# Magnitudes for the fp8 rounding of the down stage held in PSUM, its start reordered, block maxima and one gather moved in gate-up

### What does this kernel compute?

```python
def _fp8_block_qdq(v):
    vb = v.reshape(*lead, C // BLK, BLK)                      # BLK = 16
    s = jnp.maximum(jnp.max(jnp.abs(vb), -1, keepdims=True) / 448.0, 1e-08)
    q = (vb / s).astype(jnp.float8_e4m3fn).astype(jnp.float32) * s
def _quant_act(x2d, reorder_index, select_num):               # select_num = 128
    g = jnp.maximum(jnp.max(jnp.abs(x2d)) / (448.0 * 6.0), 1e-08)
    xr = (x2d / g)[:, reorder_index]
    normal = _fp8_block_qdq(xr[:, :n]); outl = xr[:, n:]
    q1 = _fp8_block_qdq(outl); q2 = _fp8_block_qdq(outl - q1)
    return jnp.concatenate([normal, q1, q2], axis=1), g
A, g = _quant_act(x2, ri_in, 128)
h = silu(A @ Wg.T * g) * (A @ Wu.T * g)
Am, gm = _quant_act(h, ri_mid, 128)
y = Am @ Wd.T * gm
```

### What was edited?

The down stage's magnitudes are now made by ScalarE (absolute value times a constant) straight from h into a PSUM area of three banks (MG), where the outliers' temporaries live as well; VectorE's rounding takes the larger of the magnitude and a least value, and its exponent mask is gone for the full tile. The outliers' rescaling and adding move from GpSimd to VectorE, so GpSimd multiplies 1248 columns in place of 1376. The transposes have one PSUM area (HT) in place of two. At the stage's start VectorE divides tile 0 itself. In gate-up the block maxima of a tile are taken after the first chunk of the next tile, and the second gather is issued after GpSimd's first steps.

```diff
@@ -28,6 +28,10 @@
 ROUND_FP8 = 1.5 * 2.0 ** 20
 ROUND_FP8_LEAST = ROUND_FP8 * 2.0 ** -6
 W_TOP = 16.0
+
+
+MAG_SCALE = 2.0 ** 20 * (1 - 2.0 ** -8)
+MAG_LEAST = 1.5 * 2.0 ** -6
 
 
 class Chain:
@@ -196,15 +200,23 @@
 
 
         hA = [XG[:, i * HID:(i + 1) * HID] for i in range(2)]
-        hm = [XG[:, (2 + i) * HID:(3 + i) * HID] for i in range(2)]
         ATW = IT * P
         ht_hi = [qa_all[:, i * ATW // 2:(i + 1) * ATW // 2].bitcast(F16) for i in range(2)]
         ht_lo = [mixed[:, i * ATW // 2:(i + 1) * ATW // 2].bitcast(F16) for i in range(2)]
         y_out = [GT[:, i * N:(i + 1) * N] for i in range(2)]
-        h_tmp = XG[:, 4 * HID:4 * HID + 2 * SELECT + 2 * SELECT // BLK]
+        OUT_N = SELECT // BLK
+        NORMAL = HID - SELECT
+
+        MG = PS[:, 3:6, :].rearrange("p b c -> p (b c)")
+        o_q = MG[:, HID:HID + SELECT]
+        o_r, o_m = MG[:, 0:SELECT], MG[:, SELECT:2 * SELECT]
+        o_top, o_inv = MG[:, 2 * SELECT:2 * SELECT + OUT_N], MG[:, 2 * SELECT + OUT_N:2 * SELECT + 2 * OUT_N]
+        o_t = XG[:, 2 * HID:2 * HID + SELECT]
+        o_s, o_rs = (XG[:, 2 * HID + SELECT + i * OUT_N:2 * HID + SELECT + (i + 1) * OUT_N] for i in range(2))
+        HT = PS[:, 0:3, :].rearrange("p b c -> p (b c)")
 
         RCP = (NT - 1) * TOK
-        assert 4 * HID + 2 * SELECT + 2 * SELECT // BLK <= RCP and HB <= P
+        assert 2 * HID + SELECT + 2 * OUT_N <= RCP and HB <= P and HID + SELECT <= 3 * 512
 
         small_loaded = sem("small_loaded")
         x_loaded = sem("x_loaded")
@@ -305,13 +317,11 @@
         h_round_steps = sem("h_round_steps")
         h_outlier_steps = sem("h_outlier_steps")
         h_divided = [sem(f"h_divided{i}") for i in range(2)]
-        h_exponents = [sem(f"h_exponents{i}") for i in range(2)]
-        h_constants = [sem(f"h_constants{i}") for i in range(2)]
+        h_magnitudes = sem("h_magnitudes")
         h_rounded = [sem(f"h_rounded{i}") for i in range(2)]
         h_outliers = [sem(f"h_outliers{i}") for i in range(2)]
         h_rescaled = [sem(f"h_rescaled{i}") for i in range(2)]
         h_scales = sem("h_scales")
-        h_quantised = [sem(f"h_quantised{i}") for i in range(2)]
         h_transposed = [sem(f"h_transposed{i}") for i in range(2)]
         h_upper = [sem(f"h_upper{i}") for i in range(2)]
         h_lower_ready = [sem(f"h_lower_ready{i}") for i in range(2)]
@@ -579,23 +589,27 @@
                 nc.gpsimd.tensor_tensor(A[:, N - SELECT:N], A[:, N - SELECT:N], qa[1][:, 0:SELECT],
                                         ALU.add).then_inc(a_quantised[u], 1)
 
+            def gate_up_tile(ii, u, ahead):
+                i1, u1, a1 = later(ii, u, 1)
+                i3, u3, a3 = later(ii, u, 3)
+                if a1 <= ahead:
+                    times_scale(i1, u1)
+                    add_outliers(i1, u1)
+                if a3 <= ahead:
+                    copy_out(i3, u3)
+
             def gate_up_pass(ii, ahead):
                 for u in range(2):
-                    i1, u1, a1 = later(ii, u, 1)
-                    i3, u3, a3 = later(ii, u, 3)
-                    if a1 <= ahead:
-                        times_scale(i1, u1)
-                        add_outliers(i1, u1)
-                    if a3 <= ahead:
-                        copy_out(i3, u3)
-
-
-            gather_half(1)
+                    gate_up_tile(ii, u, ahead)
+
+
             pool.wait_ge(x_gathered[0], NT * 16)
             times_scale(0, 0)
+            add_outliers(0, 0)
             copy_out(1, 0)
-            add_outliers(0, 0)
-            gate_up_pass(0, 2)
+            gate_up_tile(0, 0, 2)
+            gather_half(1)
+            gate_up_tile(0, 1, 2)
             pool.wait_ge(x_gathered[1], NT * 16)
             with pool.Fori(1, PAIRS - 2) as ii:
                 gate_up_pass(ii, 2)
@@ -613,18 +627,10 @@
 
             def times_scale_h(ii, u):
                 t = ii * 2 + u
-                A = hA[u]
+                A = hA[u][:, 0:NORMAL]
                 since(pool, h_rounded[u], ii + 1)
-                nc.gpsimd.tensor_tensor(blk(A), blk(A), bc(h_blk[:, bass.ds(t * HB, HB)], HB),
+                nc.gpsimd.tensor_tensor(blk(A), blk(A), bc(h_blk[:, bass.ds(t * HB, HB - OUT_N)], HB - OUT_N),
                                         ALU.mult).then_inc(h_rescaled[u], 1)
-
-            def add_outliers_h(ii, u):
-                A = hA[u]
-                since(pool, h_outliers[u], ii + 1)
-                outliers_times_scale(h_tmp, outliers_scaled, TILES + (ii * 2 + u + 1))
-                since(pool, h_rescaled[u], ii + 1)
-                nc.gpsimd.tensor_tensor(A[:, HID - SELECT:HID], A[:, HID - SELECT:HID], h_tmp[:, 0:SELECT],
-                                        ALU.add).then_inc(h_quantised[u], 1)
 
             def final(ii, u):
                 since(pool, y_scaled_ready, ii * 2 + u + 1)
@@ -643,20 +649,15 @@
                         times_scale_h(i2, u2)
                     if a4 <= ahead:
                         over_scale(i4, u4)
-                    if a2 <= ahead:
-                        add_outliers_h(i2, u2)
-
-            pool.wait_ge(h_scales, 1)
-            over_scale(0, 0)
+
             pool.wait_ge(h_scales, 2)
             over_scale(0, 1)
-            over_scale(1, 0)
             pool.wait_ge(h_scales, 3)
             times_scale_h(0, 0)
-            add_outliers_h(0, 0)
+            pool.wait_ge(h_divided[0], 1)
+            over_scale(1, 0)
+            times_scale_h(0, 1)
             over_scale(1, 1)
-            times_scale_h(0, 1)
-            add_outliers_h(0, 1)
             passes_ahead(pool, down_pass)
             final(PAIRS - 1, 1)
 
@@ -961,12 +962,17 @@
                 pe.wait_ge(h_ready[slot], PAIRS * 3)
 
             def h_transpose(ii, u):
-                since(pe, h_quantised[u], ii + 1)
-                since(pe, h_upper[u], ii)
-                since(pe, h_lower_ready[u], ii)
+                since(pe, h_rescaled[u], ii + 1)
+                since(pe, h_outliers[u], ii + 1)
+                if u == 1:
+                    since(pe, h_upper[0], ii + 1)
+                    since(pe, h_lower_ready[0], ii + 1)
+                else:
+                    since(pe, h_upper[1], ii)
+                    since(pe, h_lower_ready[1], ii)
                 for it in range(IT):
                     r = rows(it)
-                    last = nc.tensor.transpose(PS[0:r, 3 * u + it // 4, (it % 4) * P:(it % 4 + 1) * P],
+                    last = nc.tensor.transpose(PS[0:r, it // 4, (it % 4) * P:(it % 4 + 1) * P],
                                                hA[u][:, it * P:it * P + r], ident[:, :])
                 last.then_inc(h_transposed[u], 1)
 
@@ -1212,17 +1218,22 @@
             passes_ahead(act, gate_up_pass)
 
 
-            def h_constant(ii, u):
-                since(act, h_exponents[u], ii + 1)
-                round_constant(hm[u], hm[u]).then_inc(h_constants[u], 1)
+            def h_magnitude(ii, u):
+                t = ii * 2 + u
+                since(act, h_divided[u], ii + 1)
+                if u == 1:
+                    since(act, h_outliers[0], ii + 1)
+                else:
+                    since(act, h_outliers[1], ii)
+                nc.scalar.activation(MG[:, 0:HID], H[:, bass.ds(t * HID, HID)], ACT.Abs,
+                                     scale=MAG_SCALE).then_inc(h_magnitudes, 1)
 
             def h_hi(ii, u):
                 since(act, h_transposed[u], ii + 1)
                 since(act, y_done[u], ii)
-                src = PS[:, 3 * u:3 * u + 3, :].rearrange("p b c -> p (b c)")
                 FULL, r = HID // P * P, rows(IT - 1)
-                nc.scalar.copy(ht_hi[u][:, 0:FULL], src[:, 0:FULL])
-                nc.scalar.copy(ht_hi[u][0:r, FULL:FULL + P], src[0:r, FULL:FULL + P]).then_inc(h_upper[u], 1)
+                nc.scalar.copy(ht_hi[u][:, 0:FULL], HT[:, 0:FULL])
+                nc.scalar.copy(ht_hi[u][0:r, FULL:FULL + P], HT[0:r, FULL:FULL + P]).then_inc(h_upper[u], 1)
 
             def y_scaled(ii, u):
                 since(act, y_done[u], ii + 1)
@@ -1240,11 +1251,12 @@
                     if a1 <= ahead:
                         h_hi(i1, u1)
                     if a3 <= ahead:
-                        h_constant(i3, u3)
-
-            for t in range(3):
-                h_constant(t // 2, t % 2)
+                        h_magnitude(i3, u3)
+
+            h_magnitude(0, 0)
+            h_magnitude(0, 1)
             h_hi(0, 0)
+            h_magnitude(1, 0)
             passes_ahead(act, down_pass)
             y_scaled(PAIRS - 1, 1)
 
@@ -1607,17 +1619,16 @@
                     if a1 <= ahead:
                         round_x(i1, u1)
                     hidden(ii, 3 * u)
+                    if u == 1:
+                        hidden_reciprocals(ii, 0, hidden_max(ii, 0))
+                    elif not (isinstance(ii, int) and ii == 0):
+                        hidden_reciprocals(ii - 1, 1, hidden_max(ii - 1, 1))
                     if a2 <= ahead:
```

(108 more changed lines are left out.)

### Where does the old version spend its time?

The page is one execution under the profiler, slowest core; times in us unless marked ns, Lnnn a source line. Parts: engine busy times, 40 slices in busy tenths (PEclk is TensorE's granted clock), DMA queues, the critical chain, the costliest instruction groups (busy, mean ns, idle before and its releaser), DMA issues.

```text
span 938.6 us, 13660 instructions
## 1 busy us (share of the span) xinstructions
PE 648.7 (69%) x4488; PEld 375.0 (40%) x4488; DVE 690.6 (74%) x1162; ACT 376.7 (40%) x475; POOL 450.2 (48%) x397
## 2 busy tenths in 40 slices
PE   1520378777878776519999898999901776775777
PEld 1520254444545455314454444445401343343333
DVE  0998795565665767935878777787469999999990
ACT  0642478888888888312121211112111221222221
POOL 6845406676766777221211111120036686686761
PEclk9775598999999999758999999999965978988899
DMA  5924711222221211640000000000000011110111
GB/s 180 347 106 165 248 34 42 62 64 60 59 70 48 74 54 45 204 156 1 0 1 0 0 0 0 0 1 23 1 0 0 12 45 34 45 44 12 45 46 57
DMA packets 35828, 55.94 MB, mean 60 GB/s; under 512 B 6240, under 2 KB 20576, under 8 KB 35280
## 3 DMA queue, kind: packets, MB, share of 16 engines
q1 hardware_dynamic: 31648, 37.19, 12.5%
q0 software_dynamic: 4144, 18.29, 5.6%
HBM read 30.94 MB, written 18.22 MB: 52 GB/s over the span
## 4 chain that ended last, share of the span: by engine, by line
DVE 29%; issue 28%; POOL 21%; PE 16%; ACT 3%; DMA 2%; POOLq 1%; DVEq 1%; SPq 0%; ACTq 0%
PE PS L934 10%; POOL H L506 9%; POOL H L611 3%; DVE h_blk L1588 3%; DVE XG L1269 2%; DVE XG L1491 2%; DVE H L1273 2%; POOL qa_all L566 2%; POOL XG L626 2%; DVE XG L1502 2%; DVE w_gu L1305 1%; DVE XG L1663 1%; DVE XG L1662 1%; DVE ln L1597 1%; DVE H L1577 1%
## 5 line engine op out<-in xcount | busy, mean ns | idle before, releaser
L934 PE MATMUL PS<-w_gu,mixed 128*128 128x464 f16 (+1 forms) x1152 | 229.4, 359 | 1.3 <-DVE mixed L1570 1.3
L506 POOL TENSOR_TENSOR H<-H 128x1024 f16<-128x1024 f32 x64 | 136.3, 2132 | 63.6 <-ACT H L1107 63.6
L934 PEld LDWEIGHTS PS<-w_gu,mixed 128*128 128x128 f16 x1152 | 112.8, 98 | 108.2 <-issue 2.3
L981 PE MATMUL PS<-w_down,qa_all 128*128 128x512 f16 (+1 forms) x352 | 114.1, 408 | 0.0
L1357 DVE TENSOR_REDUCE mixed<-PS 128x2 f32<-128x1024 f32 x64 | 78.0, 1219 | 40.9 <-PE PS L753 37.6
L566 POOL TENSOR_TENSOR qa_all<-qa_all,a_blk 128x512 f32<-128x512 f32 x16 | 16.9, 1057 | 177.6 <-DVE qa_all L1491 168.9
L969 PE MATMUL PS<-ident,XG 128*128 128x128 f32 (+1 forms) x176 | 33.9, 365 | 92.7 <-POOL XG L626 92.7
L1185 ACT ACTIVATE mixed<-PS,sc 128x464 f32<-128x464 f32 (+1 forms) x48 | 30.6, 637 | 106.7 <-PE PS L934 106.7
L1101 ACT ACTIVATE H<-PS 128x1024 f32<-128x1024 f32 x64 | 65.6, 1025 | 11.9 <-PE PS L778 10.1
L1577 DVE SCALAR_TENSOR_TENSOR H<-PS,sc,mixed 128x464 f32 (+3 forms) x48 | 33.3, 694 | 50.3 <-ACT mixed L1185 50.1
L981 PE MATMUL PS<-w_down,mixed 128*128 128x512 f16 (+1 forms) x176 | 69.9, 397 | 0.0
(11 more groups left out here) (182 smaller groups left out, 1340.4 us busy)
## 6 DMA issues: line engine op xcount, KB each, us to landing
H<-XG SPq DMA_DIRECT2D x192, 32.0 KB, 1.9
wt_scratch<-H SPq DMA_DIRECT2D x10, 512.0 KB, 2.7
H<-in_x SPq DMA_DIRECT2D x16, 256.0 KB, 5.5
qa_all<-in_ctx_in SPq DMA_DIRECT2D x16, 256.0 KB, 2.7
x_scratch<-H SPq DMA_DIRECT2D x16, 256.0 KB, 2.0
xt_scratch<-H SPq DMA_DIRECT2D x16, 256.0 KB, 3.0
xg<-x_scratch SPq DMA_DIRECT2D x16, 256.0 KB, 2.8
out_y<-xg SPq DMA_DIRECT2D x16, 256.0 KB, 2.0
```

The lines of the kernel that those rows point to most:

```text
L506: nc.gpsimd.tensor_tensor(p_lo[slot], p32[half], p_hi[slot], ALU.subtract).then_inc(p_lower_ready[half], 1)
L934: last = nc.tensor.matmul(PS[:, 2 * w + slot, 0:w_n], a[u][:, jt * P:(jt + 1) * P], b[:, cc:cc + w_n], start=(k == 0), stop=(k == 3 * NT - 1))
L981: last = nc.tensor.matmul(PS[:, 6 + u, :], a[u][0:r, it * P:(it + 1) * P], b[0:r, it * N:(it + 1) * N], start=(k == 0), stop=(k == 3 * IT ...
```

### How long did it take before?

| what | before |
|---|---|
| time, 3 runs | 941.12 us median (938.75 to 941.57) |
| profiled execution | 940.48 us, span 938.6 us |
| busy over the span | TensorE 69%, VectorE 74%, ScalarE 40%, GpSimd 48% |
| 700 to 800 us | VectorE 95.0 us busy, GpSimd 70.1, TensorE 57.6, ScalarE 23.5; granted clock 0.76 |
| 800 to 900 us | VectorE 94.6 us, GpSimd 72.3, TensorE 70.8, ScalarE 24.7; granted clock 0.87 |
| 455 to 580 us (gate-up) | TensorE 116.6 us of 125, VectorE 97.2; granted clock 1.00 |
| VectorE, one tile of the down stage (means, 770 to 900 us) | mask L1653 3.23, rounding L1662 1.59 and L1663 1.70, left over L1491 1.16, small multiply L1502 2.50, lower half L1684 0.66 + 0.66 + 0.42 and L1687 0.28; nine further outlier steps 0.16 to 0.29 each |
| GpSimd, one tile there | L611 3.17, L618 2.53, L632 1.86, L626 1.72, L571 1.12 |
| GpSimd, shortest of the same | L632 1.27, L571 0.40 |
| ScalarE, one tile there | constant L1190 1.44, upper half 1.23 + 0.26, output 0.69 |
| TensorE, one tile there | 11 transposes 1.65 us at clock 1.0, 2.61 at 0.5; a matmul every 0.216 us at 1.0, every 0.43 at 0.5 |
| same small multiply L1502 where GpSimd is idle (gate-up, 409.46 us) | 0.17 |

### What was predicted before the run?

VectorE was taken to bound the down stage, before and after. Gains of 60 (loop), 14 (stage start), 10 (gather) and 15 (gate-up loop) summed to 99 us, so 842 us, range 824 to 867 us.

### Faster or slower?

The edit saved 10.3% of the run time.

| kernel | time, us | ratio to the kernel before (95% interval) |
|---|---|---|
| before | 940.12 (938.75 to 941.57, 4 runs) | |
| after | 843.81 (841.68 to 844.79, 4 runs) | 0.8972 (0.8948 to 0.8997) |

What follows compares the result with a forecast made beforehand.

Steps and rivals of the forecast that it cites:

- 60 us for the loop: Down stage loop: fourteen periods each shorter by 4.2 us, giving 60 us.
- 14 for the start of the stage: Down stage start: with VectorE dividing tile 0, first lower half near 703.5 instead of 717.38, giving 14 us.
- 10 for the gather: Gate-up start: GpSimd idles 8.64 us behind four gathers; with these later, the first product starts about 10 us sooner.
- 15 for gate-up: Gate-up loop: later maxima remove most of TensorE's 1.53 us wait a tile, 1.1 us over 14 tiles, 15 us.
- a mask of 3.24 us beside a GpSimd multiply: Down stage, VectorE: exponent mask is long only because GpSimd runs a 2.53 us multiply; the wait should vanish.
- a multiply of 8 columns of 2.50 us: Down stage, VectorE: this multiply also waits for the GpSimd instruction beside it; the wait should vanish.
- 10.0 us a tile: Down stage period after the change, set by VectorE; least sure term, 9.3 to 11.3 us; 14.2 us before.
- The two rounding passes: Down stage loop, VectorE: two passes of about 1.65 and 1.5 us in each tile.
- the outlier steps: Down stage loop, VectorE: fifteen small steps of 0.2 to 0.4 us, 4.7 us a tile.
- the lower half: Down stage loop, VectorE: this part of a tile's work takes 2.1 us.
- TensorE would stay within the period at full clock: Down stage loop: TensorE needs 1.7 us for transposes and 7.2 for products, about 9, below VectorE's 10.0.
- The way to slower: Down stage: one PSUM transpose area keeps TensorE at half clock, 16.9 us a tile; gate-up gain fails; about 966 us.

### Why was the prediction right?

The kernel was forecast at 842 us, between 824 and 867, and took 843.8 where the kernel before took 940.1. The main cause of the 96 us is that VectorE and GpSimd no longer hold each other up in the down stage: with the magnitudes and the outliers' temporaries moved from PSUM to SBUF and nothing else changed, the new kernel took 912.3 us, 68.5 us more, and its tile 13.8 us in place of 9.3. That is 4.5 of the 4.9 us by which a tile in the middle of the loop became shorter.

That the sum came so near is partly luck. It was 60 us for the loop, 14 for the start of the stage, 10 for the gather and 15 for gate-up; the traces have 63.3, 13.9, 7.2 and 12.8. One term was 3 us too low, two were 5 us too high together.

**The waits between VectorE and GpSimd.** The prediction read a mask of 3.24 us beside a GpSimd multiply, and a multiply of 8 columns of 2.50 us, as waits, since a subtraction reading PSUM kept its time in such a place. This was right. With the magnitudes in SBUF the second rounding pass, the subtraction over the 128 outlier columns and the scaling over 8 columns took 2.40, 2.20 and 1.94 us; with PSUM they take 1.46, 0.29 and 0.17. Cutting GpSimd's division to 16 columns freed exactly the one beside it (1.94 to 0.17), and 24.1 us in all; with the magnitudes in PSUM the same cut gave nothing (844.1 us). The Trainium skill, page "SBUF — State Buffer", section "Who interferes with whom", says that a VectorE instruction with two SBUF inputs contends with a GpSimd instruction that reads SBUF, and one with at most one SBUF input outside the two-port modes does not. The runs agree in the pairs shown here, also in the order: an instruction of GpSimd that began inside a VectorE pass took 2.11 us in place of 1.28.

The argument from two inputs does not cover the mask, which has one. It was long all the same, 3.2 us in the loop, and ended 0.7 us after the multiply beside it. Once, at the start of the stage, it began before GpSimd did and took 0.87 us, while GpSimd's instruction over 128 columns took 0.96 in place of 0.40. From the timeline of the kernel before:

```profile
710.24 0.87 DVE L1653 TENSOR_SCALAR XG<-H 128x1376 int32<-128x1376 int32 x1
710.40 0.96 POOL L571 TENSOR_TENSOR XG<-XG 128x128 f32<-128x128 f32 x1 [2.25 <-DVE XG L1526]
```

So it too was waiting, and the change took it away and did not give it a place in PSUM. No run kept the mask with the magnitudes in PSUM; how much of the gain needed both is not shown.

**The work that moved.** That the mask left VectorE and the outliers' add came to it gained nothing by itself. From the all-reduce of the maximum of h to the end the traces have 252.8 us before and 175.6 after, 77.2 less. With the magnitudes in SBUF it is 246.9 us, so 71.3 of the 77.2 hang on their place; with only the division of tile 0 back on GpSimd it is 181.5, which is the other 5.9. Each of these is one execution.

**The period.** Forecast 10.0 us a tile with VectorE setting the pace, measured 9.3, with VectorE busy 92 us of 100. The two rounding passes take 3.1 us as forecast (3.15), the outlier steps 4.5 (forecast 4.7) and the lower half 1.75 (forecast 2.1). A tile gains 4.9 us and not 4.2, but only in the middle of the loop, and fourteen times 4.9 would be 69: the forecast had the tile too long and the number of full gains too high, and 60 us became 63.3. The forecast that TensorE would stay within the period at full clock held: it was granted 1.00 there, against 0.85 before. The way to slower, TensorE held at half clock by the single area for the transposes, did not come; TensorE waits 0.8 us a tile there, for the lower half.

**The start of the down stage.** Forecast 14 us, measured 13.9. With tile 0's division back on GpSimd the kernel took 849.0 us, 5.2 more, for GpSimd starts only 7.1 to 7.5 us after its all-reduce; by the traces the start was then 6.0 us longer. With the magnitudes in SBUF it was 5.9 us longer. The remaining 2 us were not taken apart.

**Gate-up.** For the loop 15 us were forecast and 12.8 measured between the first product and the all-reduce; with the maxima put back alone the kernel took 858.0 us, 14.2 more, and TensorE waited 1.0 to 1.5 us a tile again. These waits were 15.4 us in all before and are gone, but 3.1 us of new ones stand in front of the products, most of it for the lower half on VectorE. The prediction had no term for them.

For the gather 10 us were forecast and 7.2 came, 7.4 in the run that put it back (851.2 us). This is the term that was furthest off. The first rescale did come 9.9 us sooner. But VectorE's chain of small steps for the outliers, which before was done while GpSimd stood idle, now lies behind the start of the rescale: from the rescale to TensorE's transposes it is 4.3 us and not 2.6. From the transposes to the first product it is 4.2 us and not 3.3, since VectorE gets to the next tile's scaling later, and ScalarE, which takes that tile's constant ahead of the upper half, starts the constant 2.2 us after the transposes and not 1.2. The prediction took the path behind GpSimd as unchanged. It also took GpSimd's idle time behind the gathers as what the move would save. The idle time is still there, 7.66 us behind the all-reduce; the gathers and the wait for their data left the path, 10.1 us in the kernel before.

### What carries over to other kernels?

When a VectorE instruction is far longer than others of its size, look at what GpSimd does at that time: if it ends with a GpSimd instruction, or its own usual length after one, the time is a wait that counts as busy, and giving one of its two inputs a place in PSUM can remove it without any change to the work. Look for what is left as well: in gate-up of the kernel after, a multiply of 8 columns with both inputs in SBUF still takes 0.81 us at 484.40 where 0.17 would do, and ends with GpSimd's instruction beside it. Here lightening GpSimd helped only while such pairs existed. A GpSimd stream stood idle for 7 to 8.6 us where it went from an all-reduce to elementwise work, or the other way, and gathers in between came on top; first work that something waits for belongs ahead of that or on another engine.

### What did the runs show of the hardware that was not expected?

- The place of the operands costs VectorE almost nothing. The pass over 1376 columns took 1.59 us from PSUM and SBUF and 1.59 from SBUF alone, and the 128-column products 0.29 in both; only the two one-input steps over 128 columns grew, the mask from 0.23 to 0.29 and the scaling with a least value from 0.23 to 0.30. The Trainium skill, page "Perfetto Trace Analysis", section "Optimizing Scalar/DVE Operations", gives VectorE's data-access overhead as about 60 ns on SBUF and 125 ns on PSUM. In the durations of the two-input instructions here that difference does not show.
- A short GpSimd instruction can cost twice. GpSimd's last addition for an output tile needs 1.28 us; beside SBUF operands it waited for the first rounding pass, appeared as 2.11 us, and then held up the second pass by 0.94 us.
- GpSimd stood still for 7.0 to 7.8 us behind the all-reduce of the maximum of h in every kernel, whether its next instruction had 1376 columns or 16 (7.1, and 7.2 or 7.4 us). It also stood still for 8.1 to 8.6 us behind the first four gathers, where an all-reduce follows, and for 8.6 and 8.3 us behind the second four in the two kernels where these stand between the all-reduce and elementwise work. Each time the trace has two instructions at the beginning that the timeline leaves out. From the line view of the kernel after, for the division behind the all-reduce:

```profile
L625 POOLq MODIFY_POOL_CONFIG  x2: 82/82/83, 666.1 to 666.1; - x2
```

- Where the four gathers stand between elementwise instructions, no such pair is there, and GpSimd starts 0.1 us after VectorE has made its next input. So the standstill may belong to the change from one kind of work to the other, and not to the gathers. No run separates the two. An all-reduce followed by gathers had 4.8 us between them, a wait for the data.
